# An expert stage in blocks of 500 tokens instead of 374, and a reordered attention stage, in a three-stage audio tower

## The edit

In the expert stage a block has 500 tokens in four full tiles of 125, taken from all tokens in one row of 11,968. There are 24 blocks instead of 32; the last one starts 32 tokens early, so that it is full, and those 32 tokens are computed and written twice. A load or a store of a block is one DMA instead of two. The pipeline is fully unrolled, by a new function, with no hardware loop. The padded columns that are multiplied stay 12,000 in all (32 x 375, 24 x 500).

In attention, "fill" and "store_rel" come later: fill moves from the end of chain 2 to chain 3, one iteration on, behind a new wait for the division of the sequence two before, and "load_pos" is placed behind it. The residual "sum" moves from ahead of the first layer norm of an iteration to behind its variance. Of the eight idle matmuls of an iteration, the one at 12.9 is now at 8.5 and the one at 14.0 is left out.

```diff
-BLOCK = 2 * TOKENS
-TILES, TILE = 3, 125
-LAST_TILE = BLOCK - (TILES - 1) * TILE
+TILES, TILE = 4, 125
+BLOCK = TILES * TILE
+BLOCKS = -(-BATCH * TOKENS // BLOCK)
...
-IDLE = (5.6, 5.7, 8.3, 8.4, 11.1, 11.2, 12.9, 14.0)
+IDLE = (5.6, 5.7, 8.3, 8.4, 8.5, 11.1, 11.2)
...
-    [("q", 1, 2.9), ("q_out", 1, 4.6), ("rel", 1, 5.4), ("rel_out", 1, 7.3), ("kv", 1, 8.1), ("kv_out", 1, 10.0),
-     ("fill", 0, 10.5)],
-    [("store_rel", 32, 0), ("load_pos", 64, 3.0)],
+    [("q", 1, 2.9), ("q_out", 1, 4.6), ("rel", 1, 5.4), ("rel_out", 1, 7.3), ("kv", 1, 8.1), ("kv_out", 1, 10.0)],
+    [("fill", 0, 2.1), ("store_rel", 32, 5.8), ("load_pos", 64, 8.0)],
...
-    [("sum", 1, 5.5)],
+    [("sum", 1, 6.9)],
...
-    [("load", 32, 2.3)],
+    [("load", 16, 2.3)],
...
-    [("store", 32, 2.3)]]]
+    [("store", 16, 2.3)]]]
...
+def walk_out(chains, pieces, do):
+
+    order = chains_order(chains)
+    for i in range(pieces + len(chains) - 1):
+        for k, n in order:
+            if 0 <= i - k < pieces:
+                do(k, n, chains[k][n][0], i - k, (i - k) % RING, (i - k) // RING)
...
-                pool.wait_ge(project_done, count_before(chains, k, REL_MADE, b))
+                pool.wait_ge(project_done, count_before(chains, 2, REL_MADE, b))
+                if due(count := 2 * (b - 2) + 2):
+                    pool.wait_ge(divided, count)
...
-    blocks = BATCH * TOKENS // BLOCK
+    blocks = BLOCKS
...
+    def rows_of(dram, blk):
+
+        first = min(blk * BLOCK, BATCH * TOKENS - BLOCK)
+        return dram[first:first + BLOCK, :].rearrange("(c p) e -> p c e", p=TILE)
...
-                sp.dma_start(hx[:, place, 0:TILES - 1, :], first).then_inc(loaded[place], 16)
-                sp.dma_start(hx[0:LAST_TILE, place, TILES - 1, :], last).then_inc(loaded[place], 16)
+                sp.dma_start(hx[:, place, :, :], rows_of(attended, blk)).then_inc(loaded[place], 16)
...
-                sp.dma_start(first, result[:, place, 0:TILES - 1, :]).then_inc(stored[place], 16)
-                sp.dma_start(last, result[0:LAST_TILE, place, TILES - 1, :]).then_inc(stored[place], 16)
-
-        walk(sp, chains, blocks, do)
+                if blk == blocks - 1:
+                    sp.wait_ge(stored[(blk - 1) % RING], 16 * ((blk - 1) // RING + 1))
+                sp.dma_start(rows_of(out, blk), result[:, place, :, :]).then_inc(stored[place], 16)
+
+        walk_out(chains, blocks, do)
```

More of the change, by code:

```diff
@@ L1501, in do @@
             if name == "load":
-                first, last = parts(attended, blk)
                 if due(count := count_through(chains, 4, blk - RING)):
                     sp.wait_ge(finish_done, count)
-                sp.dma_start(hx[:, place, 0:TILES - 1, :], first).then_inc(loaded[place], 16)
-                sp.dma_start(hx[0:LAST_TILE, place, TILES - 1, :], last).then_inc(loaded[place], 16)
+                sp.dma_start(hx[:, place, :, :], rows_of(attended, blk)).then_inc(loaded[place], 16)
             elif name == "store":
-                first, last = parts(out, blk)
                 sp.wait_ge(finish_done, count_through(chains, 4, blk))
-                sp.dma_start(first, result[:, place, 0:TILES - 1, :]).then_inc(stored[place], 16)
-                sp.dma_start(last, result[0:LAST_TILE, place, TILES - 1, :]).then_inc(stored[place], 16)
-        walk(sp, chains, blocks, do)
+                if blk == blocks - 1:
+                    sp.wait_ge(stored[(blk - 1) % RING], 16 * ((blk - 1) // RING + 1))
+                sp.dma_start(rows_of(out, blk), result[:, place, :, :]).then_inc(stored[place], 16)
+        walk_out(chains, blocks, do)
         for place in range(RING):
-            sp.wait_ge(stored[place], 32 * blocks // RING)
+            sp.wait_ge(stored[place], 16 * blocks // RING)
     @block.scalar
@@ L1561, in do @@
                 act.activation(moeT[:, :], ps_o[:, 0:tokens], ACT.Copy).then_inc(finish_done, 1)
-        walk(act, chains, blocks, do)
+        walk_out(chains, blocks, do)
     @block.vector
@@ L1574, in do @@
                 if n == 0:
-                    dve.wait_ge(loaded[place], 32 * turn + 32)
+                    dve.wait_ge(loaded[place], 16 * turn + 16)
                     if due(before):
@@ L1660, in do @@
                 dve.wait_ge(finish_done, before)
-                if n == first_of_finish and due(32 * turn):
-                    dve.wait_ge(stored[place], 32 * turn)
+                if n == first_of_finish and due(16 * turn):
+                    dve.wait_ge(stored[place], 16 * turn)
                 normalise_step(dve, name, before, finish_done, total[:, place, :, :], result[:, place, :, :],
@@ L1676, in do @@
                    .then_inc(finish_done, 1)
-        walk(dve, chains, blocks, do)
+        walk_out(chains, blocks, do)
     @block.gpsimd
@@ L1692, in do @@
                 pool.tensor_tensor(root[:, 1, :], root[:, 1, :], power[:, :], ALU.pow).then_inc(finish_done, 1)
-        walk(pool, chains, blocks, do)
+        walk_out(chains, blocks, do)
     @block.tensor
@@ L1780, in do @@
                 last.then_inc(finish_done, 1)
-        walk(pe, chains, blocks, do)
+        walk_out(chains, blocks, do)
 def ssm_attention_experts_kernel(nc, x, ssm, att, ffn, out):
@@ L1799, in ssm_attention_experts_kernel @@
     with ExitStack() as ctx:
-        experts(nc, ctx, ffn, attended.rearrange("(n b) l e -> n (b l) e", b=2),
-                out.rearrange("(n b) l e -> n (b l) e", b=2))
+        experts(nc, ctx, ffn, attended.rearrange("n l e -> (n l) e"),
+                out.rearrange("n l e -> (n l) e"))
 def state_space_arrays(inputs):
```

## The computation

```python
# attention, for each of 64 sequences, t = 187 tokens, 4 heads of 16
pos = (rel @ Wpos.T + bpos).reshape(t, t, h, hd)      # rel: positions clipped to -30..30
qk_score = jnp.einsum('bhtd,bhsd->bhts', q + u_bias, k)
pos_score = jnp.einsum('bhtd,tshd->bhts', q + v_bias, pos)
attn = jax.nn.softmax((qk_score + pos_score) / math.sqrt(hd), axis=-1)
ctx = jnp.einsum('bhts,bhsd->bhtd', attn, v)
# experts, for each token: E = 16 experts, K = 2, hidden 128
topk_vals, topk_idx = jax.lax.top_k(x @ gate_w + gate_b, K)
topk_w = jax.nn.softmax(topk_vals, axis=-1)
h = jax.nn.relu(jnp.einsum('bsh,ehf->bsef', x, w1) + b1)
expert_out = jnp.einsum('bsef,efh->bseh', h, w2) + b2
moe = jnp.sum(topk_w[..., None] * jnp.take_along_axis(expert_out, topk_idx[:, :, :, None], axis=2), axis=2)
y = x + moe                                            # then a layer norm with gamma and beta
```

## The kernel as it stood

| what | us |
|---|---|
| time, median of 3 runs (8406.96 to 8422.1) | 8416.97 |
| profiled execution, its own time | 8434.11 |
| span of its trace | 8432.3 |
| first load of the expert stage | 7520.7 |
| attention, 7000 to 7200: TensorE / VectorE / GpSimd busy | 153.44 / 174.13 / 106.29 |
| the same stretch: granted clock of TensorE | 1.00 |
| experts, 7800 to 8000: TensorE / VectorE / ScalarE busy | 163.87 / 116.54 / 74.44 |
| the same stretch: granted clock of TensorE | 0.93 |

### Its profile

The page is one execution under the profiler, slowest core; times in us unless marked ns, Lnnn a source line. Parts: engine busy times, 40 slices in busy tenths (PEclk is TensorE's granted clock), DMA queues, the critical chain, the costliest instruction groups (busy, mean ns, idle before and its releaser), DMA issues. The chain is left out here.

```text
span 8432.3 us, 130398 instructions
## 1 busy us (share of the span) xinstructions
PE 6224.7 (74%) x43472; PEld 2543.4 (30%) x43472; DVE 7239.9 (86%) x7069; ACT 5486.1 (65%) x11398; POOL 6265.6 (74%) x4108
## 2 busy tenths in 40 slices
PE   5677777777777777777777777777776577778888
PEld 1222222222222222222222222222222255543333
DVE  6799999999999999999999999999997588865555
ACT  4567777777777777777777777777776455543333
POOL 4789899899988898989989898999886455520000
PEclk7778888888888888888888888888877699989989
DMA  5788888888888888888888888888886444430000
GB/s 164 236 279 284 282 285 278 277 293 283 286 285 279 286 285 281 288 280 281 288 286 286 280 283 282 283 284 280 283 285 221 143 128 130 128 81 7 8 7 7
DMA packets 979395, 1937.89 MB, mean 230 GB/s; under 512 B 583763, under 2 KB 666900, under 8 KB 978820
## 3 DMA queue, kind: packets, MB, share of 16 engines
q1 hardware_dynamic: 930500, 1918.43, 69.9%
q10 hardware_dynamic: 48320, 12.29, 0.8%
HBM read 1459.60 MB, written 438.45 MB: 225 GB/s over the span
## 5 line engine op out<-in xcount | busy, mean ns | idle before, releaser
L700 DVE TENSOR_TENSOR_SCAN h<-ps_d,b_x 128x750 f32<-128x750 f32 (+1 forms) x3584 | 5863.6, 1698 | 473.0 <-ACT ps_d L608 275.6
L608 ACT ACTIVATE ps_d<-ps_d,decay 128x750 f32<-128x750 f32 (+2 forms) x6144 | 3507.8, 639 | 1705.6 <-PE ps_d L825 1687.4
L737 POOL TENSOR_TENSOR b_x<-b_x,b_in 128x750 f32<-128x750 f32 x2048 | 3290.6, 1646 | 388.1 <-DMA b_x<-u_rows 259.3
L825 PE MATMUL ps_d<-stack,pick 128*128 128x238 bf16 (+6 forms) x9728 | 2087.0, 327 | 1203.0 <-DVE h L700 1171.9
L740 POOL TENSOR_TENSOR b_x<-b_x,b_in 128x750 f32<-128x750 f32 (+1 forms) x1536 | 2473.7, 1646 | 468.5 <-DMA b_x<-u_rows 466.9
L854 PE MATMUL ps_y<-h,c_out 128*32 128x256 f32 x21504 | 1904.6, 440 | 313.2 <-ACT y_sb L626 300.3
L825 PEld LDWEIGHTS ps_d<-stack,pick 128*128 128x128 bf16 x9728 | 757.7, 105 | 2851.5 <-DVE h L700 2276.7
L626 ACT ACTIVATE y_sb<-ps_y 128x512 f32<-128x512 f32 (+1 forms) x1408 | 854.4, 607 | 113.2 <-PE ps_y L854 107.6
L854 PEld LDWEIGHTS ps_y<-h,c_out 128*32 128x32 f32 x21504 | 488.8, 116 | 1110.9 <-ACT y_sb L626 582.4
L1689 POOL TENSOR_TENSOR root_ffn<-root_ffn,power_ffn 125x3 f32<-125x3 f32 x32 | 27.2, 852 | 710.1 <-DVE root_ffn L1002 710.1
L1652 DVE TENSOR_TENSOR weighted<-ps_m,active 128x375 f32<-128x375 f32 x512 | 257.5, 545 | 303.2 <-ACT active L1534 297.4
(11 more groups left out here) (168 smaller groups left out, 5544.1 us busy)
## 6 DMA issues: line engine op xcount, KB each, us to landing
b_x<-u_rows SPq DMA_DIRECT2D x1536, 750.0 KB, 5.5
y_scratch<-y_sb SPq DMA_DIRECT2D x384, 768.0 KB, 6.9
b_x<-u_rows SPq DMA_DIRECT2D x256, 748.0 KB, 6.3
spread<-rel_sc SPq DMA_DIRECT2D x128, 423.0 KB
y_scratch<-y_sb SPq DMA_DIRECT2D x128, 384.0 KB, 4.5
pos<-spread SPq DMA_DIRECT2D x128, 280.5 KB
stack<-part SPq DMA_DIRECT2D x96, 187.5 KB, 6.9
y_nat<-y_scratch SPq DMA_DIRECT2D x1024, 12.0 KB, 4.1
```

What stands on the lines that cost most here:

```text
L608: last = act.activation(d, d, ACT.Exp, scale=decay[:, stage, e:e + 1])
L700: dve.tensor_tensor_scan(h[:, g % 2, place * wide:(place + 1) * wide], ps_d[:, d_slot(stage, s), 0:wide], b_x[:, slot, half:half + wide], ...
L737: last = pool.tensor_tensor(b_u, b_u, b_in[0][:, 0:n], ALU.mult)
L825: last = pe.matmul(to[:, a:b], pick[:, r, :], stack[stage][:, q, a - j * n:b - j * n], start=True, stop=True)
```

## A guess before measuring

It took VectorE to set attention's order, with the late positions' chain holding an iteration at 11.8 us. Attention's 30 us and the experts' 57 made 87 to 90 us less: 8328 us, between 8275 and 8375.

## Measured

Run time went down by 0.63%.

The changed kernel takes 8360.49 us (median of 4 runs, 8359.05 to 8380.37), the kernel before 8419.24 us. The ratio is 0.9937, with a 95% interval of 0.9922 to 0.9953: 59 us or 0.6% faster. The forecast was 8328 us, in a range of 8275 to 8375.

A forecast was written before the change was run, and what follows sets the result against it.

The forecast's parts named there:

- 57 us less in the experts: Expert stage: 24 blocks of 35.6 us make 855 us, 57 less than the 912 us before.
- 30 us less in attention: Attention: an iteration goes from 12.3 to 11.8 us, which over 62 iterations gives 30 us.
- a block goes to 35.6 us: Expert stage: a block grows from 28.4 to 35.6 us, as ranking, normalising and holding TensorE up grow little.
- The pure time of a pair of experts: Expert stage: a pair of experts was estimated to go from 2.04 to about 2.6 us.
- ramps and unrolling: Expert stage: ramps and the unrolling of the pipeline were put at nothing.
- a bound of 11.1 us: Attention: VectorE's work bounds an iteration at 10.8 us, about 11.1 with the products the addition waits for.
- the iteration of 11.8 us: Attention: the later chain of filling, store and load of positions ends last and holds the iteration at 11.8 us.
- 3.8, 4.8 and about 4 us: Attention: estimated lengths of filling, store and load in the chain that brings the positions to the addition.
- the 1.5 us that were to be saved: Attention, VectorE, each iteration: 0.8 us from the division, 0.4 from a small scaling, 0.3 from the sum.
- the strongest way to end slower: Attention: fewer idle products and later positions drop TensorE to 1.2 GHz; iteration 14 us, time about 8465; slower 0.04.
- two idle matmuls fewer: Attention: two idle products fewer on TensorE, given with the longer wait for positions as reason for the 1.2 GHz level.
- what the sum was put at: Attention, VectorE: moving the residual sum into a wait for GpSimd gives 0.3 us an iteration.

## Review

### Why the time fell inside the range, with one of its two terms of the wrong sign

The kernel became 59 us faster because the experts' stage got shorter by more than attention got longer. With the changed experts and the old attention the kernel took 8327.5 us, 92 less than before; the changes to attention then cost 33, and the whole change took 8360.5. (The two traces, each of an execution above its kernel's median, say 84 and 19.) The forecast of 8328 us was made of 57 us less in the experts and 30 us less in attention. The first was too small, the second had the wrong sign, and the errors offset each other in part. That the time lies inside the range is luck: with the 57 us that were forecast for the experts, and attention as it was measured, it would have been about 8395 us by an estimate from these times, above the range's end at 8375.

**The experts: right in kind, too small.** The step was that the same 12,000 columns in 24 blocks save the fixed parts, and that a block goes to 35.6 us, the stage divided by its blocks. In that measure a block took 34.5 us (827.3 by 24), against 28.5 before (28.4 by the forecast); in steady state the blocks came every 33.3 us. The pure time of a pair of experts came out as estimated (2.55 us between two pairs, for 2.6). The step that "ramps and unrolling" give nothing missed: with the expert stage of the old kernel unrolled, still 374 tokens a block, the stage went from 911.6 to 888.2 us and the time from 8421.3 to 8405.9. Its blocks came every 27.1 us, where the same ones in the hardware loop had come every 28.2 and the unrolled ones ahead of the loop every 27.2. So by the traces 23 of 84 us are the loop and 61 the new block, close to the 57 that were forecast for it; by the times it is 15 of 92, and 76.

**Attention: the work saved on VectorE was right, what it is worth was not.** The division fell from 2.505 to 1.714 us once the filling no longer ran beside it, and the small scaling from 0.70 to 0.29. The Trainium skill says in SBUF — State Buffer, section "SBUF: two separate sides", that VectorE and GpSimd share a port pair as an exclusive lock, taken by a VectorE operation with two SBUF inputs against a GpSimd one that reads SBUF. The trace agrees as to who disturbs whom: the division reads two tensors in SBUF, while the addition, which reads one from PSUM, takes 1.713 us in both kernels although a filling runs beside it in both (after: the filling from 7005.49 to 7009.05, the addition from 7006.04), and beside it the wide filling keeps its 1.255 us. It agrees less on the loser that waits in full while the other runs at its own speed: division and wide filling both came out long (2.505 and 2.727 us, for 1.714 and 1.255 apart). But the forecast also took VectorE's work for what sets the iteration, with a bound of 11.1 us once the positions are on time. With the way of the positions shortened and the fast division kept, the iteration was 11.94 us, as VectorE then waited for TensorE's score products (27.0 us in 400) and ScalarE's exponentials (14.6). That kernel took 8310.1 us, and the one with the slow division and the early filling 8311.2: the 1.2 us saved on VectorE gave nothing that the times can show.

**The step that failed: the iteration of 11.8 us.** The forecast named the right chain: filling, store, load of the positions and the next addition. Its terms, 3.8, 4.8 and about 4 us, add up to 12.6, and how they give 11.8 it does not say. The rows let one redo it. A filling waits for a division and leads to an addition, and VectorE then needs its way from an addition to the end of the next division; the two together span two iterations. Before, that way took 12.0 us:

```profile
7099.88 1.71 DVE L1240 TENSOR_TENSOR scores<-ps_s,pos 96x1496 f32<-96x1496 f32 x1 [0.19 <-PE ps_s L1370]
...
7109.43 2.49 DVE L1263 TENSOR_TENSOR scores<-scores,inverse 96x1496 f32<-96x1496 f32 x1
```

Less the 1.5 us that were to be saved it is 10.5, and half of 12.6 + 10.5 is 11.6, near the forecast. Measured, the chain took 13.6 us from the filling's start at 7005.49: filling 3.56, store to load 4.73, load to addition 5.21 where about 4 was put without a row that shows a landing. And the way back took 12.1 us (from 7006.04 to 7018.13, the end of the division of 7016.42) and 11.5 in the next iteration (from 7019.06 to 7030.56). Half the sums is 12.9 and 12.6; the mean iteration took 12.71. The chain did not end last each time: of the 32 additions in 6900 to 7300 us, 17 waited for the load and 15 for TensorE's score products.

**Why the way back took 1.0 to 1.6 us more than that.** It holds a wait that was not there before: 1.44 and 0.84 us for the exponentials, ahead of the division. The addition is late against TensorE's order, so the maximum, the first exponential and the copy of the relative scores behind it on ScalarE are late too. TensorE's hole ahead of the key product grows from 1.57 to 2.05 us in the mean, and in 19 of 31 iterations a stretch at 1.2 GHz follows it, as the 3.3 us behind 7011.70. The transpositions in that stretch end late, with a third idle matmul ahead of the last of them; the last exponentials stand behind its copy; the division waits for them. The forecast had named the slow clock as the strongest way to end slower, and it did come, though at 0.91 in the mean and with 12.7 us, not 14. The reason that it gave holds in one half only. It counted two idle matmuls fewer, where there is one fewer (seven for eight); with all eight where they were and the filling moved, the clock was 0.93, and with the seven as changed and the filling back it was 0.98. So it is the moved filling that brings the slow clock, more than the missing idle matmul, and not through the late positions alone: with their way shortened the clock was still 0.94 and the hole 1.79 us in the mean. The Trainium skill says in TensorE: Matmul & The Clock Gate, section "Loop structure matters more than you think", that the order of the loop settles whether matmuls stay at the full clock, with a wait for DMA between them as the bad example; the trace agrees (1.00 before, 0.91 after), with the wait one engine away.

**What shows it.** With only the second store of the scores cut to one row, all engine work the same, the kernel took 8310.1 us, 50 us less than the whole change, and the addition's wait for the DMA in 400 us fell from 22.5 to 0.7 us. (That wait is one count over the loads of the positions and of the residual behind them, which were not taken apart.) With the filling, its store and the load back where they were it took 8311.2 us. With two more idle matmuls in TensorE's hole, and the positions as late as before, it took 8333.9 us and the clock rose to 0.97. So the moved filling costs 49 us net of what it saves on VectorE, by way of the late positions; roughly half of that, 27 us, came back together with the clock. The two added matmuls also shift what stands behind them on TensorE, so it is not shown that all of the 27 us is the clock.

**The idle matmuls and the sum.** Both moved, with the filling left in place, gave 16 us (8327.5 to 8311.2), near to 0.3 us for each of 64 iterations, which is what the sum was put at. Beside the moved filling, the new places of the idle matmuls cost instead: with the old ones the kernel took 8338.0 us, some 22 less.

### What to carry to other kernels

A step that makes room on the busiest engine by starting a transfer later has to be priced with the whole way to the transfer's reader, from measured landings, and with what each engine's fixed order does once that reader is late. Two engines that disturb each other for 1.2 us an iteration can be the cheaper state: here a slow division with early positions beat a fast one with late positions by 49 us, and a fast one with early positions was no faster than the slow one. When a total comes out inside its range, compare its terms stage by stage; here 59 us came of some 90 that were forecast, one term 35 us better and the other some 63 us worse, and the part that lost could simply be left out.

### What the hardware showed that was not expected

- The hardware loop over four blocks costs 0.9 us a block or 3.7 us a turn (28.16 against 27.24 us a block, by the trace of the kernel before), and unrolling it gave 15 us. The Trainium skill puts a branch at about 51 ns and a compare-and-branch at about 108 ns (Advanced Engine Details and Errata, "Control Flow Timing"). One of each in a turn would be about 0.16 us, an estimate from these two figures, so the branches alone would not account for it; what does was not taken apart.
- Holes of TensorE a little longer than before were followed by stretches at 1.2 GHz, in a stretch of attention (6900 to 7300 us) that had kept 2.4 GHz throughout. Before, all 32 holes ahead of the key product were 1.52 to 1.63 us long and none was followed by one; after, 31 were 1.76 to 2.53 us long and 19 were. The length of the hole alone does not settle it: of those of 1.81 us some were followed by 1.2 GHz (7011.28) and some were not (7126.3). Two idle matmuls more brought the mean granted clock from 0.91 back to 0.97, and there most holes of 2.10 us stayed at 2.4 GHz.
